# Value tiles whose columns are all content, and one store of 128 rows per pair of units

### What does this kernel compute?

```
scores = (einsum('bqhd,bkhd->bhqk', q_c, k_c) + einsum('bqhd,bkd->bhqk', q_r, k_r)) / scale
attn   = softmax(scores)                          # b = 8 sequences of 256, h = 128 heads
out    = einsum('bhqk,bkhd->bqhd', attn, v_c)     # d = 4
x      = x + out.reshape(b, s, 512) @ Wo
```

### What was edited?

Before, a column group of P.V belongs to one head h and one sequence b of the two units. Its 32 columns interleave the 16 of the first unit's tile (even columns) with the 16 of the second's (odd columns), the others being zero, and sums over both units fall into the same 32 rows. After, a column group belongs to one unit and one sequence; its 32 columns are the 16 of head 0 beside the 16 of head 1. The tile of a head is 16 columns of content and 32 of zeros (`3 * OR`), and a window of 32 columns is cut so that it holds one head's content and zeros for the other. There are 32 matmuls of the same shape per pair in both. The rows of OSB then have the order (sequence, head, d, term), so one DMA of 128 rows takes the place of four of 32. VST grows, and two small tiles move to make room.

```diff
-        VST = sbuf(set_b, "VST", [P, 2, 2 * (64 * GT + 1)], BF16)
+        VST = sbuf(set_b, "VST", [P, NT, 2, 3 * OR], BF16)
...
-            nc.gpsimd.memset(VST[:, :, :], 0.0).then_inc(m["vst_init"], 1)
+            nc.gpsimd.memset(VST[:, :, :, :], 0.0).then_inc(m["vst_init"], 1)
...
-            for a in range(2):
-                for b in range(2):
-                    ones = values(a)[:, b, :, :, :, NV]
-                    nc.gpsimd.memset(ones, 1.0).then_inc(m["vst_init"], 1)
+            nc.gpsimd.memset(values(0, NT)[:, :, :, :, NV], 1.0).then_inc(m["vst_init"], 1)
...
-        def values(a):
-
-            return VST[:, a, :].rearrange("p (g n) -> p g n", g=2)[:, :, 0:64 * GT].rearrange(
-                "p g (t h d e u) -> p g t h d e u", t=GT, h=2, d=HD, e=NTERM)[:, :, :, :, :, :, 0]
-
-        def value_tile(t, n, h):
-
-            at = 64 * GT * (t % 2) + 64 * n + 32 * h
-            return VST[:, t // 2, at:at + 32]
+        def values(t0, t1):
+
+            return VST[:, t0:t1, :, 0:OR].rearrange("p t h (d e) -> p t h d e", e=NTERM)
+
+        def value_tile(n, h):
+
+            block = VST[:, n, :, :].rearrange("p h c -> p (h c)")
+            return block[:, 32 * h:32 * (h + 1)]
...
-                sp.wait_ge(x, i * (TURN // G * 64))
+                sp.wait_ge(x, i * (TURN // G * 16))
...
-                for j in range(4):
-                    h, b = j // 2, j % 2
-                    parts = att[2 * t6 + b:2 * t6 + b + 3:2, bass.ds(p6 * 2 + h, 1)].rearrange("g a d e n -> (a d e) g n")
-                    sp.dma_start(parts, OSB[32 * j:32 * (j + 1), t6 // 2, :]).then_inc(sums_out[t6 // 2], 16)
+                sp.dma_start(att[2 * t6:2 * t6 + 4, bass.ds(p6 * 2, 2)].rearrange("c h d e n -> c (h d e) n"),
+                             OSB[:, t6 // 2, :]).then_inc(sums_out[t6 // 2], 16)
...
-            raw = VA[:, 2 * GT * a:2 * GT * (a + 1), bass.ds(pair * 8, 8)].rearrange(
-                "p (g t) (h d) -> p g t h d", g=2, h=2)
-            rest = VR[:, :, :, :].rearrange("p (g t) h d -> p g t h d", g=2)
+            raw = VA[:, 2 * GT * a:2 * GT * (a + 1), bass.ds(pair * 8, 8)].rearrange("p t (h d) -> p t h d", h=2)
+            rest = VR[:, :, :, :]
...
-                return values(a)[:, :, :, :, :, e]
+                return values(2 * GT * a, 2 * GT * (a + 1))[:, :, :, :, e]
...
-                for u in (k - 6, k - 5):
-                    for kt in range(2):
-                        for half_p in (PH, PL):
+                for kt in range(2):
+                    for half_p in (PH, PL):
+                        for h in range(2):
                             for j in range(4):
-                                h, b = j // 2, j % 2
+                                u, b = k - 6 + j // 2, j % 2
                                 at = 1024 * b + 512 * kt + S * h
-                                last = nc.tensor.matmul(PVO[32 * j:32 * (j + 1), :], value_tile(u % G, 2 * b + kt, h),
+                                last = nc.tensor.matmul(PVO[32 * j:32 * (j + 1), :],
+                                                        value_tile(u % G * GT + 2 * b + kt, h),
                                                         half_p[:, u % G, at:at + S],
-                                                        start=(u == k - 6 and kt == 0 and half_p is PH),
-                                                        stop=(u == k - 5 and kt == 1 and half_p is PL))
+                                                        start=(kt == 0 and half_p is PH and h == 0),
+                                                        stop=(kt == 1 and half_p is PL and h == 1))
```

More of the change, by code:

```diff
@@ L134, in build @@
         VR = sbuf(set_b, "VR", [P, 2 * GT, 2, HD], F32)
-        sbuf(set_b, "b_gap", [P, 448], F32)
+        MXS = sbuf(set_b, "MXS", [P, 2, 8], F32)
+        NM = sbuf(set_b, "NM", [8, 2, P], F32R)
+        sbuf(set_b, "b_gap", [P, 176], F32)
         XAH = sbuf(set_b, "XAH", [P, DC, TOK], F32R)
@@ L142, in build @@
         WRL = sbuf(set_b, "WRL", [P, 2, DC * P], F32R)
-        NM = sbuf(set_b, "NM", [8, 2, P], F32R)
         WRAW = sbuf(set_b, "WRAW", [P, 2, DC * P], F32)
-        VST = sbuf(set_b, "VST", [P, 2, 2 * (64 * GT + 1)], BF16)
+        VST = sbuf(set_b, "VST", [P, NT, 2, 3 * OR], BF16)
         VA = sbuf(set_b, "VA", [P, NT, H * HD], F32)
         PL = sbuf(set_b, "PL", [P, G, 4 * 512], F16)
-        MXS = sbuf(set_b, "MXS", [P, 2, 8], F32)
         b_xn = sbuf(set_b, "b_xn", [P, 2, D], F32)
@@ L1351, in dve_step @@
                 if active(i, k, 9):
-                    dve.wait_ge(sums_out[a], i * (TURN // G * 64) + ((k - 10) // G + 1) * 64)
+                    dve.wait_ge(sums_out[a], i * (TURN // G * 16) + ((k - 10) // G + 1) * 16)
                 nc.vector.tensor_copy(OSB[:, a, :], PVO).then_inc(m["pv_out"], 1)
@@ L1471, in _ @@
                 project_pool(pool)
-                pool.wait_ge(m["vst_init"], 5)
+                pool.wait_ge(m["vst_init"], 2)
                 pool.wait_ge(sp1["v_out"], NT)
```

### What does the profiler show before the change?

How to read it: one execution, slowest core, us unless ns; L and a number is a source line. 1 busy time by engine, 2 the same in 40 slices (tenths; PEclk the granted TensorE clock), 3 DMA queues, 4 the chain that set the end, 5 groups by cost and what they waited for, 6 DMA issues and landing times.

```text
span 2738.8 us, 53779 instructions
## 1 busy us (share of the span) xinstructions
PE 2644.7 (97%) x16052; PEld 2144.6 (78%) x16052; DVE 1572.5 (57%) x2757; ACT 1614.6 (59%) x1984; POOL 1693.5 (62%) x1455
## 2 busy tenths in 40 slices
PE   7999999987999999999999999999999996899999
PEld 5878888865788888888888888888888885788887
DVE  7772223164677777777777777777777772322222
ACT  3431222153888888888888888888888884121221
POOL 2441000010899999999999999999999995620000
PEclk9999999987999999999999999999999998999999
DMA  3212000057343333333333333433333335510000
GB/s 134 58 53 70 16 15 15 1 194 248 78 100 89 99 91 95 95 93 95 94 92 94 99 88 96 99 87 98 94 93 98 93 92 197 165 39 4 15 16 16
DMA packets 130889, 233.34 MB, mean 85 GB/s; under 512 B 29074, under 2 KB 55698, under 8 KB 130195
## 3 DMA queue, kind: packets, MB, share of 16 engines
q1 hardware_dynamic: 128722, 228.45, 30.5%
q10 hardware_dynamic: 2112, 4.19, 0.4%
HBM read 103.55 MB, written 60.82 MB: 60 GB/s over the span
## 4 chain that ended last, share of the span: by engine, by line
PE 71%; POOL 2%; DMA 2%; ACT 1%; issue 1%; DVE 1%; SPq 1%; POOLq 0%; ACTq 0%; DVEq 0%
PE psum L54 13%; PE psum L55 13%; PE psum L56 13%; PE psum L1238 8%; PE psum L1300 8%; PE psum L1299 8%; PE psum L1273 5%; POOL PL L1160 2%; PE psum L1281 1%; SPq L760 1%; DMA XTL<-att_n 0%; DMA exq<-X 0%; PE psum L360 0%; DMA b_xn<-att 0%; DMA att<-OSB 0%
## 5 line engine op out<-in xcount | busy, mean ns | idle before, releaser
L1160 POOL TENSOR_TENSOR PL<-PB,PH 128x1024 f16<-128x1024 f32 x512 | 1089.7, 2147 | 43.4 <-ACT PH L1318 40.0
L1338 DVE TENSOR_REDUCE MXS<-psum 128x2 f32<-128x512 f32 x1024 | 656.8, 682 | 31.7 <-PE psum L1238 5.2
L1318 ACT CAST PH<-PB 128x1024 f16<-128x1024 f32 x512 | 535.8, 1047 | 44.0
L1314 ACT ACTIVATE PB<-psum 128x1024 f32<-128x1024 f32 x512 | 523.4, 1022 | 29.3 <-POOL PL L1160 22.5
L54 PE MATMUL psum<-XAH,WRH 128*128 128x512 f32 x1024 | 413.3, 404 | 1.1 <-ACT VA L908 0.7
L1300 PE MATMUL psum<-X,K 128*128 128x512 f32 x1024 | 407.8, 398 | 0.0
L1299 PE MATMUL psum<-X,K 89*128 89x512 f32 x1024 | 406.1, 397 | 1.6 <-DVE NM L1357 1.6
L55 PE MATMUL psum<-XAH,WRL 128*128 128x512 f32 x1024 | 405.4, 396 | 0.0
L56 PE MATMUL psum<-XAL,WRH 128*128 128x512 f32 x1024 | 404.8, 395 | 0.0
L345 POOL TENSOR_TENSOR rstd<-veps,minus_half 128x4 f32<-128x4 f32 x24 | 26.0, 1082 | 533.6 <-DVE veps L332 512.4
L495 ACT ACTIVATE SG<-psum 128x512 f32<-128x512 f32 x88 | 52.6, 598 | 513.8 <-PE psum L56 513.8
(11 more groups left out here) (135 smaller groups left out, 4266.7 us busy)
## 6 DMA issues: line engine op xcount, KB each, us to landing
X<-X SPq DMA_DIRECT2D x256, 256.0 KB, 3.0
RAW<-in_ffw SPq DMA_DIRECT2D x44, 384.0 KB, 3.1
WRAW<-in_wrope SPq DMA_DIRECT2D x64, 256.0 KB, 3.2
att<-OSB SPq DMA_DIRECT2D x512, 32.0 KB, 1.9
b_xn<-att SPq DMA_DIRECT2D x32, 512.0 KB, 5.1
exq<-X SPq DMA_DIRECT2D x48, 256.0 KB, 2.9
exk<-X SPq DMA_DIRECT2D x48, 256.0 KB, 3.0
K<-exk SPq DMA_DIRECT2D x256, 48.0 KB
```

Of the source, the lines that this page charges most:

```text
L1160: nc.gpsimd.tensor_tensor(PL[:, k % G, half_at], PB[:, b, :], PH[:, k % G, half_at], ALU.subtract).then_inc(m["p_low"], 1)
L1314: nc.scalar.activation(PB[:, b, :], ST[b], ACT.Exp, scale=SC).then_inc(m["exps"], 1)
L1318: nc.scalar.copy(PH[:, slot, 1024 * b:1024 * (b + 1)], PB[:, b, :]).then_inc(m["p_high"], 1)
L1338: nc.vector.tensor_reduce(MXS[:, (k - 1) % 2, 2 * j:2 * j + 2], MX[j % 2].rearrange("p (q n) -> p q n", q=2), AXX, ALU.max).then_inc(m["ma ...
```

### How long did it take before?

| | |
|---|---|
| median of 3 runs | 2740.67 us (2738.17 to 2745.12) |
| the profiled execution | 2740.6 us, its span 2738.8 us, granted TensorE clock 0.984 |
| busy over the span | PE 2644.7 us (97%), DVE 1572.5 us (57%), ACT 1614.6 us (59%), POOL 1693.5 us (62%) |
| POOL in the attention slices (of 40) | busy 9 tenths or more in nearly all from 14 to 32 |
| low half PL on POOL (L1160) | 512 times, 2147 ns each; four per pair |
| P.V matmuls (L1273) | first 901.4 us and last 2288.4 us in the stretch 900:2300, 111 pairs |
| stores att<-OSB | 512 issues of 32 KB, 550/584/2277 ns min/median/max on SP |
| the sync engine's idle time, 900:2300 | 138.8 us until ACT L1328, 129.2 us until DVE L1357 |

### Faster or slower?

Run time stayed within half a per cent, down by 0.33%.

| | before | after |
|---|---|---|
| median of 6 runs | 2739.44 us (2738.12 to 2745.12) | 2731.51 us (2728.61 to 2734.97) |
| ratio | | 0.9967, 95% interval 0.9953 to 0.998 |
| span of the profiled execution | 2738.8 us | 2733.2 us |

The kernel is 7.9 us faster. The interval excludes 1, and the gain is just over 0.3%, though the interval reaches to either side of that border. The 6 runs of before hold the 3 shown above.

A forecast was written before the change was run, and what follows sets the result against it. The prediction took the attention's 12.6 us pairs as limited by GpSimd and TensorE, GpSimd looking like the pacer. Its sum was 2740.7 minus 0 to 2 us for end-of-attention issues; it forecast 2738 us, range 2718 to 2747.

The forecast's parts named there:

- the pacer: GpSimd in the attention: its subtractions, value operations, gaps, weight split and division make up the whole 12.6 us per pair.
- The stores: Sync engine: three of four store issues go, 1.75 us per pair, none of it on the path in 128 pairs.
- the 32 regrouped matmuls: P.V on TensorE: 32 matmuls of the same shape in the same four groups, so no change.
- The saving at the end: End of the attention: fewer issues save about 1.8 us on the last chain, partly swallowed by the 7.1 us store landing.
- the likeliest case: Whole kernel: no change, 2738 us; within 0.3% was given a chance of 0.60.
- The sum, 2740.7 minus 0 to 2: Whole kernel: 2740.7 us less 0 to 2 us from store issues at the end, with GpSimd's element counts unchanged.
- side case: GpSimd's three VST writes: halving their 120 ns excess saves 0.18 us x 128 pairs = 23 us, giving about 2720 us.
- The pause ahead of P.V: TensorE ahead of P.V: its largest pause, 0.4 us per pair, put down to issue; one followed ended as GpSimd finished PL.
- The way to a slower kernel: GpSimd's three VST writes: runs of 4 elements with jumps add 60 ns each, giving 2764 us; slower by over 0.3%: 0.13.

### Why the forecast of no change was near, and which of its steps failed

- **The main cause.** GpSimd writes each bf16 term of the values to a tile with a fixed pitch between the four values of a head. The change halves that pitch from 16 to 8 bytes, and the three writes per pair fell from 472, 473 and 492 ns to 332, 334 and 343 ns. GpSimd, whose low halves of the exponentials P.V waits for, had been the pacer by a little, and the time fell by 7.9 us, from 2739.4 to 2731.5 us, until TensorE set the pace. With that packing in the kernel before, its matmul groups and four stores per pair kept, the time was 2729.7 us (ratio 0.9962); with the pitch put back to 16 bytes under the new groups, and with four stores, it was 2740.7 us (ratio 1.0003). That is the whole of the gain.
- **The stores were judged rightly.** The forecast said that the three store issues saved per pair are off the path, since the sync engine was idle 268 us of 1387 and nobody waited for it. With four stores put back into the changed kernel, of 336 ns an issue, it took 2731.0 us, against 2731.5. With the values packed in the kernel before and four stores of 634 ns an issue it took 2729.7 us.
- **P.V was judged rightly too.** The forecast took the 32 regrouped matmuls for as long as the old ones. They take 273 ns each in both kernels, and with the new groups but the old pitch and four stores the kernel took 2740.7 us, as before the change.
- **The saving at the end did not come.** The forecast allowed 0 to 2 us from three issues less in the last pair. The last store landed 9.1 us after the copy to OSB before and 9.2 us after. It gave nothing: the one last store of 128 KB took 9.18 us from issue to landing, where the last of four took 7.11 us.
- **The term that was missing from the likeliest case.** The sum, 2740.7 minus 0 to 2, took GpSimd's four operations that split the values as unchanged, and kept the pitch as a side case. That step failed. (The 2738 us that was forecast lies a little below what this sum gives.) The rows already held the warning: a write to the spaced tile took 120 ns more than one to a contiguous tile of the same 64 elements. The side case guessed that half of this would go, 60 ns off each of three writes. All of it went: the three writes lost 139 to 149 ns each, and at 332 to 343 ns they take hardly longer than the contiguous one, now 328 ns.
- **How much a saving on GpSimd is worth was sized wrongly.** The forecast called GpSimd the pacer and valued its saving at nearly its whole length (0.18 us per pair, 23 us, less what TensorE's limit keeps). The listed durations became 0.45 us shorter per pair, more than twice that, GpSimd's busy time fell by 0.35 us per pair, and the time fell by only 0.065 us per pair. GpSimd did set the pace, but by 0.07 us of 12.6: one copy of 0.30 us more per pair made the kernel before 20.4 us slower, the same copy in the changed kernel made no difference (2732.8 us), and a further value operation taken out gained nothing (2730.7 us). Behind the edge TensorE, with 1200.00 us busy in 1200, holds 12.56 us per pair.
- **That the measured time lies inside the range has luck in it.** The lower end of the range stands near the 2720 us of that side case. The side case took the saving for half of what it was or less, and its worth for about five times too large, and the two errors worked against each other. With the measured saving of 0.45 us, the same way of pricing would have taken off up to 0.45 x 128 = 58 us, far below the range.
- **The pause ahead of P.V was misread.** The forecast took 0.4 us per pair ahead of P.V, which the profile puts down to issue, for a pause of TensorE, and said that one of them ended as GpSimd finished. It is one of the weight loads, 44.5 us in 1400 before. It still is 39.9 us after the change, when GpSimd has time to spare and the matmuls are listed as busy without a pause. The matmuls themselves had paused 3.7 us in 1200.
- **The way to a slower kernel, runs of four elements with jumps that lengthen the writes, did not happen.** All three writes got shorter.

The chance of a gain over 0.3% was put at 0.27 and that of no change at 0.60; the ratio of 0.9967 lies just over that border, with an interval of 0.9953 to 0.998 on both sides of it. The measured 2731.5 us lies inside the range of 2718 to 2747 us.

### What carries over to other kernels?

Read the access pattern of every small GpSimd operation that a layout change touches, also if the change is about something else: here a change made in stores and matmul groups paid through the pitch of a 64-element write. Where two engines are both busy all the time, a saving on one is worth no more than the distance to the other, here 0.07 us of the 0.35 us by which GpSimd's work shrank. Adding a small known operation to the suspected pacer in both kernels shows which one is at the edge: it cost 20.4 us in one and nothing in the other.

### What did the runs show of the hardware that was not expected?

- A GpSimd write of 64 bf16 elements per partition took 472 ns at 16 bytes between neighbours and 332 ns at 8 bytes. The loop structure matters little: with the other one it took 472 and 322 ns. Reading such a tile cost much less: the subtraction that reads it and writes a contiguous tile took 352 ns with the pitch at 16 bytes and 328 ns at 8. The Trainium skill, "GPSIMD Engine Reference", section "Performance pitfalls for Q7 kernels", says that reads of SBUF whose step is over 8 bytes cost about half as much again per element; the trace agrees in the direction alone, with 24 ns more on the 328 ns of the operation that reads, and shows far more for the write, 140 ns on 332.
- The Trainium skill, "SBUF — State Buffer", section "Door 1: The DMA port swizzle", describes lines of 16 bytes in SBUF, with full rate where at least two accesses hit one line. At a pitch of 16 bytes each element lies on a line of its own and at 8 bytes two share one, and the trace agrees with where the step lies, between 472 and 332 ns. No run here tried a third pitch.
- Four issues of a 32 KB store took 584 ns each where its 32 rows of 1 KB alternated between two places in DRAM, and 336 ns where they lay one after another. One issue of all 128 rows took 623 ns. At the end of the attention the one store had landed 9.2 us after the copy to OSB, the last of four 9.1 us after it before the change, and 8.7 us after it in the changed kernel with four stores. So one large store in place of four small ones saved time on the sync engine and brought the last result no earlier.
- A GpSimd operation that waits for nothing added less than its listed duration: the copy with a median of 297 ns added 0.20 us of busy time per pair and 0.18 us to the pace of the kernel before. It started 0.30 us after a predecessor that is listed with 0.49 us.
